# Two-step graph attention: keys and queries of step 1 made pair by pair inside step 0

### Which function is being tuned?

```python
h = relu(layernorm(x)); S = adj + eye(n)               # n = 3327, D = 256
Rf = S / S.sum(1, keepdims=True); Rb = S / S.sum(0)[:, None]
Xf, Xb, Xa = h, h, h; Z = 0
for s in range(2):
    Q, K = Xa @ W1, Xa @ W3                            # 64 columns each
    logits = Q @ W2 @ K.T                              # n x n
    A = softmax(logits kept to each row's top 0.9 of probability)   # nucleus
    Xf, Xb, Xa = Rf @ Xf, Rb @ Xb, A @ Xa
    Z = Z + Xf @ U1[s] + Xb @ U2[s] + Xa @ U3[s]
return x + layernorm(h + Z) * gamma + beta
```

### What does the change do?

Only step 0 keeps its preparation at the head. In step 0 the output phase turns both tiles first and makes the pair's keys and queries for step 1 from the turned `xs` (`keys_and_queries`); ScalarE rounds them, TensorE subtracts the rounded part in PSUM by a product with minus the identity (`remainders`), ScalarE copies the remainders into a second key array, and the queries are stored. In slot GROUPS - 1 of step 0 TensorE makes six of the seven logit chunks of both tiles of step 1's first pair; the seventh follows in slot GROUPS, whose exponentials ScalarE takes there. The column sums stand in that slot too, and the scaling of `feat` follows in step 1's first slot, where the graph product waits for it tile by tile. VectorE adds `part` inside the first window instead of after the collections. ScalarE's slots are written out in a line instead of a loop, `junk` is an 8-bit array, and the scratch for software DMA is set to 1024.

```diff
-BF16 = mybir.dt.bfloat16
+F8 = mybir.dt.float8e4
-        kt = sb("kt", [P, NP], F32R)
+        kts = [sb(f"kt{s}", [P, NP], F32R) for s in range(2)]
+        kt_next = kts[1].rearrange("p (t n) -> p t n", n=P)
+        kq_hi_s = [sb(f"kqh{a}", [P, 2 * P], F32R) for a in range(TILES)]
+        q_lo_s = [sb(f"kql{a}", [P, P], F32R) for a in range(TILES)]
+        minus = [sb(f"minus_{x}", [P, P], F32R) for x in "kq"]
-        junk = sb("junk", [P, NP], BF16)
+        junk = sb("junk", [P, NP], F8)
...
+        EDGE = NC * per_tile(1, 0)
+        EDGE_ORDER = [(a, k) for a in range(TILES) for k in range(NC - 1)] + [(a, NC - 1) for a in range(TILES)]
+        EDGE_EARLY = TILES * (NC - 1)
+        eb = e[1]
...
 # SyncE
+                    if step == 0 and solve and not begin:
+                        for a in range(TILES):
+                            sp.wait_ge(kq_stored[a], 32)
+                            load_queries(a, 1, 0)
+                        load_slab(0, 0, 1, 0)
+                        load_slab(0, 1, 1, 0)
...
+                                if a == TILES - 1:
+                                    store_queries(g - 1)
...
 # TensorE: the preparation, and its waits, leave the head of step 1
-                pe.wait_ge(h_ready if step == 0 else xa_loaded, NT if step == 0 else 16)
-                if step:
-                    pe.wait_ge(op_copied, per_tile(1, 0))
-                    pe.wait_ge(gr_ready, per_tile(1, 0))
-                src = xa if step else feat
...
-                pe.wait_ge(prep_lo, NC * (step + 1))
-                if step:
-                    pe.wait_ge(xb_ready, NT)
...
+                            if step == 0:
+                                wait(pe, kq_copied, 2 * TILES * (g - 1) if not isinstance(g, int) or g >= 2 else 0)
...
+                    def edge_logits(m):
+                        a, k = EDGE_ORDER[m]
+                        if k == 0:
+                            pe.wait_ge(q_loaded[a], 32 * (GROUPS + 1))
+                        pe.wait_ge(lg_copied, EDGE + m - 1)
+                        product(lg[m % 2], qh[a], ql[a], kts[1], *CHUNKS[k])
+                    def keys_and_queries(a):
+                        t = per_tile(0, g - 1, a)
+                        i = a % 2
+                        pe.wait_ge(tr_copied, entries_before(0, g - 1) + TILES * PASSES + a + 1)
+                        if begin:
+                            pe.wait_ge(lg_copied, NC * per_tile(0, g + 2) - (TILES - 1 - a))
+                        else:
+                            pe.wait_ge(lg_copied, EDGE if solve else EDGE + EDGE_EARLY)
+                        for x, weights in enumerate((w3s, w12)):
+                            for d in range(DH):
+                                last = pe.matmul(lg[a][:, x * P:(x + 1) * P], weights[:, d, :], pt[i][:, (2 + d) * P:(3 + d) * P],
+                                                 start=x == 0 and d == 0, stop=False, skip_group_check=True)
+                        last.then_inc(kq_done, 1)
+                    def remainders(a):
+                        pe.wait_ge(kq_rounded, per_tile(0, g - 1, a) + 1)
+                        for x in range(2):
+                            last = pe.matmul(lg[a][:, x * P:(x + 1) * P], minus[x][:, :], kq_hi_s[a][:, x * P:(x + 1) * P],
+                                             start=False, stop=x == 1, skip_group_check=True)
+                        last.then_inc(kq_split, 1)
...
 # the output phase; turn: transposes of gr and xs, project: the products into op
+                        if step:
+                            for a in range(TILES):
+                                turn(a)
+                                project(a)
+                        elif begin or solve:
+                            for a in range(TILES):
+                                turn(a)
+                            keys_and_queries(0)
+                            project(0)
+                            keys_and_queries(1)
+                            remainders(0)
+                            project(1)
+                            remainders(1)
+                        else:
+                            for a in range(TILES):
+                                turn(a)
+                            for a in range(TILES):
+                                keys_and_queries(a)
+                            for a in range(TILES):
+                                remainders(a)
+                            pe.wait_ge(kq_copied, 2 * NT)
+                            for m in range(EDGE_EARLY, TILES * NC):
+                                edge_logits(m)
+                            for a in range(TILES):
+                                project(a)
+                    if step == 0 and solve and not begin:
+                        pe.wait_ge(kq_copied, 2 * TILES * (GROUPS - 1))
+                        for m in range(EDGE_EARLY):
+                            edge_logits(m)
...
+                                if step and not solve and a == 0:
+                                    pe.wait_ge(xb_ready, first + blocks)
...
 # ScalarE
+                    def round_kq(a):
+                        act.wait_ge(kq_done, per_tile(0, g - 1, a) + 1)
+                        wait(act, kq_stored[a], 32 * (g - 1))
+                        act.activation(kq_hi_s[a][:, :], lg[a][:, 0:2 * P], ACT.Copy).then_inc(kq_rounded, 1)
+                    def copy_remainders(a):
+                        t = TILES * (g - 1) + a
+                        act.wait_ge(kq_split, t + 1)
+                        act.activation(kt_next[:, bass.ds(t, 1), :].rearrange("p t n -> p (t n)"), lg[a][:, 0:P],
+                                       ACT.Copy).then_inc(kq_copied, 1)
+                        act.activation(q_lo_s[a][:, :], lg[a][:, P:2 * P], ACT.Copy).then_inc(kq_copied, 1)
...
+                        elif begin or solve:
+                            for a in range(TILES):
+                                copy_bank(base + a, a % 2, 4)
+                            round_kq(0)
+                            copy_out(0)
+                            round_kq(1)
+                            copy_remainders(0)
+                            copy_out(1)
+                            copy_remainders(1)
+                        else:
+                            for a in range(TILES):
+                                copy_bank(base + a, a % 2, 4)
+                            for a in range(TILES):
+                                round_kq(a)
+                            for a in range(TILES):
+                                copy_remainders(a)
+                            for m in range(EDGE_EARLY, TILES * NC):
+                                copy_edge(m)
+                            act.wait_ge(probed, PROBE_PASSES * rounds(1, 1))
+                            for a in range(TILES):
+                                exponential(1, 0, 1, a)
+                                copy_out(a)
+                    if step == 0 and solve and not begin:
+                        for m in range(EDGE_EARLY):
+                            copy_edge(m)
+                    if step and begin and not solve:
+                        act.wait_ge(ratio_ready, 1)
+                        act.wait_ge(gr_copied, NT)
+                        act.wait_ge(part_ready, NT)
+                        for t in range(NT):
+                            act.activation(feat[:, t, 0:D], feat[:, t, D + 1:2 * D + 1], ACT.Copy,
+                                           scale=ratio[:, t:t + 1]).then_inc(xb_ready, 1)
+                        act.wait_ge(xb_ready, NT)
...
 # VectorE
+                        if first and end and step == 0:
+                            finish(step, g)
                         if first and begin:
                             dve.wait_ge(e_ready, per_tile(step, g + 1, TILES))
                             together(first_guess())
...
+                        if step:
+                            finish(0, GROUPS)
                         for p in range(EARLY[step]):
                             probe(p, 1 - par, e[1 - par])
...
-                        if end:
-                            finish()
+                        if end and step:
+                            finish(step, g)
                         window(True)
...
                     elif end:
-                        finish()
+                        for a in range(TILES):
+                            edge_max(a, 0)
+                        ratios()
+                        for a in range(TILES):
+                            edge_max(a, 1)
...
-    nc = bacc.Bacc("TRN2", target_bir_lowering=False, num_devices=1)
+    nc = bacc.Bacc("TRN2", target_bir_lowering=False, num_devices=1, dynamic_dma_scratch_size=1024)
```

More of the change, by code:

```diff
@@ L200, in gnn_program @@
         cols_added = [sem(f"cols_added{i}") for i in range(2)]
+        minus_ready = sem("minus_ready")
+        kq_done = sem("kq_done")
+        kq_rounded = sem("kq_rounded")
```

(186 more changed lines are left out.)

151 lines of the change are left out of this document (49 added, 102 removed).

### What does the profiler show before the change?

How to read it: one execution, slowest core, us unless ns; L and a number is a source line. 1 busy time by engine, 2 the same in 40 slices (tenths; PEclk the granted TensorE clock), 3 DMA queues, 4 the chain that set the end, 5 groups by cost and what they waited for, 6 DMA issues and landing times.

```text
span 2628.9 us, 31611 instructions
## 1 busy us (share of the span) xinstructions
PE 2112.5 (80%) x8594; PEld 1488.5 (57%) x8594; DVE 2048.6 (78%) x5675; ACT 1248.7 (47%) x1710; POOL 127.1 (5%) x171
## 2 busy tenths in 40 slices
PE   2759995989999989146898999595999999999555
PEld 1447774777777777033346646363565566566244
DVE  1388888778888877851688888888898889889883
ACT  3445553555555555014355665353655655655321
POOL 1010000000000000000000000000000000000001
PEclk9989997999999999568999999797999999999877
DMA  5443441554444433003220221111112211211100
GB/s 123 118 118 88 109 109 58 121 120 92 112 111 107 111 91 83 10 2 106 82 79 14 60 58 41 47 33 40 49 38 58 58 40 46 72 42 37 33 17 21
DMA packets 94434, 181.01 MB, mean 69 GB/s; under 512 B 8832, under 2 KB 54336, under 8 KB 94272
## 3 DMA queue, kind: packets, MB, share of 16 engines
q1 hardware_dynamic: 86784, 135.07, 17.7%
q0 software_dynamic: 7488, 44.31, 8.8%
HBM read 158.89 MB, written 20.45 MB: 68 GB/s over the span
## 4 chain that ended last, share of the span: by engine, by line
DVE 37%; PE 37%; issue 10%; DVEq 6%; ACT 5%; DMA 4%; SPq 0%; ACTq 0%; POOL 0%; POOLq 0%
PE ax L464 15%; PE sg L541 9%; DVE w L866 6%; DVE e L1161 5%; DVE found L1014 5%; DVE w L1010 3%; PE tr L444 3%; DVE negmax L820 3%; DMA slab<-in_adjt 3%; DVEq L805 2%; PE op L513 2%; PE lg L477 2%; PE lg L478 2%; ACT pt L607 1%; DVEq L1012 1%
## 5 line engine op out<-in xcount | busy, mean ns | idle before, releaser
L541 PE MATMUL sg<-feat,slab 128*128 128x257 f32 (+1 forms) x2704 | 898.3, 489 | 41.3 <-DMA slab<-in_adjt 41.2
L541 PEld LDWEIGHTS sg<-feat,slab 128*128 128x128 f32 x2704 | 508.5, 190 | 416.7 <-issue 320.4
L698 ACT ACTIVATE junk<-e,minus_t 128x3327 bf16<-128x3327 f32 x144 | 442.4, 3072 | 236.8 <-DVE minus_t L859 150.3
L444 PE MATMUL tr<-ident,e 128*128 128x128 f32 x1352 | 206.5, 280 | 271.4 <-DVEq L1179 155.5
L634 ACT ACTIVATE e<-lg 128x512 f32<-128x512 f32 (+1 forms) x364 | 204.0, 566 | 445.8 <-PE lg L478 445.2
L607 ACT ACTIVATE pt<-tr 128x512 f32<-128x512 f32 (+1 forms) x442 | 238.2, 556 | 292.2 <-PE tr L444 292.0
L464 PE MATMUL ax<-xa,pt 128*128 128x256 f32 x1352 | 337.4, 393 | 49.2 <-ACT pt L607 49.2
L444 PEld LDWEIGHTS tr<-ident,e 128*128 128x128 f32 x1352 | 171.1, 145 | 318.4 <-DVEq L1179 123.7
L464 PE MATMUL ax<-feat,pt 128*128 128x256 f32 x1352 | 328.9, 385 | 6.9 <-ACT pt L607 6.9
L866 DVE SCALAR_TENSOR_TENSOR w<-e,tx 128x3327 f32<-128x3327 f32 x84 | 309.5, 3684 | 7.6 <-issue 0.6
L464 PEld LDWEIGHTS ax<-xa,pt 128*128 128x128 f32 x1352 | 253.7, 197 | 86.7 <-ACT pt L607 36.1
(11 more groups left out here) (248 smaller groups left out, 1859.7 us busy)
## 6 DMA issues: line engine op xcount, KB each, us to landing
slab<-in_adjt SPq DMA_DIRECT2D x104, 448.0 KB, 3.4
xa<-in_adjt POOLq DMA_DIRECT2D x52, 832.0 KB, 8.6
slab<-in_adjt SPq DMA_DIRECT2D x104, 384.0 KB, 3.2
part_dram<-part SPq DMA_DIRECT2D x26, 256.0 KB, 4.0
part<-part_dram SPq DMA_DIRECT2D x26, 256.0 KB, 3.0
xa<-in_x SPq DMA_DIRECT2D x1, 3328.0 KB, 15.5
qh<-q_hi SPq DMA_DIRECT2D x52, 64.0 KB, 2.7
ql<-q_lo SPq DMA_DIRECT2D x52, 64.0 KB, 2.9
```

The source lines that it names most:

```text
L444: last = pe.transpose(tr[i][:, b * P:(b + 1) * P], s, ident[:, :])
L541: last = pe.matmul(dst, slab[p % 2][:, b, :], rhs, start=j == 0, stop=False)
L698: act.activation(junk[:, 0:N], es[a][:, 0:N], fn, bias=minus_t[:, a:a + 1], accum_out=into[:, a:a + 1]).then_inc(probed, 1)
```

### What were the times without the change?

| | |
|---|---|
| time, median of 3 runs | 2630.84 us (2630.23 to 2631.69) |
| the profiled execution's own time, its span | 2630.55 us, 2628.9 us |
| PE, PEld, DVE, ACT busy | 2112.5, 1488.5, 2048.6, 1248.7 us |
| chain that ended last, by engine | DVE 37%, PE 37%, issue 10%, DVEq 6%, ACT 5%, DMA 4% |
| mean granted TensorE clock | 0.929 of full speed |

### What was predicted before the run?

The prediction took the kernel between the steps as one chain, led by TensorE's preparation. From 2631 us it took 65 for the crossing and added 15 for step 0's output phase: 2581 us, range 2562 to 2604.

### Faster or slower?

The edit saved 2.5% of the run time.

The changed kernel takes 2564.76 us (median of 4 runs, 2562.45 to 2566.66) against 2630.53 us of the kernel before, measured beside it; the ratio is 0.9752, with a 95% interval of 0.974 to 0.9764. The profiled execution took 2566.66 us with a span of 2564.9 us, 64.0 us less than the span before. VectorE has 9.0 us less to do; TensorE and ScalarE have a little more, and the weight loads 15 us more. So most of the gain is not less work: nearly the same work lies in less time.

The account below looks back on a forecast made before the run.

Parts of the forecast that it names:

- That the stretch leaves the path, and where its ends come to lie: Between the steps: TensorE's preparation leaves the path; first exponentials end near 1203 us, graph product starts near 1207.
- The two microseconds for a slow clock: Step 1's first graph product, starting 65 us earlier, loses about 2 us to a slow clock.
- The crossing's sum of 65 us: Between step 0 and step 1: the graph product starts 65 us earlier and the crossing gains about 65 us.
- Step 0's price of 15 us: Step 0's output phase: added TensorE work, less waiting saved, costs 1.3 us on eleven or twelve pairs, 15 us.
- The way to the other side: TensorE-ScalarE handshakes in series, pushing slab loads too: 6 us on each of twelve pairs cancels the gain, 2638 us; slower 0.04.

### Why the prediction came out as it did

The main cause is the crossing between the steps. Before, TensorE waited after step 0's last output product for the ratios and the reload of `xa`, made all keys and queries anew, waited for the stored queries, and computed the first logits, 77.7 us until the first graph product of step 1: 17.8 us of waiting, 41.2 of preparation, 8.2 of waiting for the queries and 10.5 of logits. The wait for the queries stands in the profile before:

```profile
1262.35 0.77 PE L477 MATMUL lg<-kt,qh 128*128 128x512 f32 x1 [8.21 <-DMA ql<-q_lo]
```

Now keys and queries are made pair by pair in step 0, and twelve of the fourteen first logit chunks in TensorE's idle slot. From the last copy of step 0's attention output to the first one of step 1 the profile shows 147.8 us instead of 218.9, 71.2 us less. Step 0 pays 9.7 us for it.

**That the stretch leaves the path, and where its ends come to lie: right.** The forecast put the end of step 1's first exponentials near 1203 us and the start of its graph product near 1207, in the time of the kernel before. Measured were 1211.88 and 1216.92; less the 9.7 us that step 0 had lost by then, 1202.2 and 1207.2. Of the gain, the logits in the idle slot are 8 to 9 us: with all of them made behind the last attention the kernel took 2573.7 us, 8.9 us more. How the rest divides among the keys and queries, the column sums and the reload of `xa` was not tried.

**The two microseconds for a slow clock: about 2.8.** The forecast let step 1's first graph product lose 2 us to a slow clock. In the profile after, TensorE's granted clock was 0.77 of full speed from 1205 to 1217 us, where it waited for copies and scalings, 0.70 in the first 8 us of the graph product and 1.00 behind. These are averages over its two levels, 1.2 and 2.4 GHz. The product's first tile took 26.2 us from start to end, with 0.9 us of it a wait for a load, where the second took 22.5. The Trainium skill ("TensorE: Matmul & The Clock Gate", What's actually happening) has the throttled state as the default which activity releases. The trace agrees: in the profile before, the clock stood at 0.50 from 1205 to 1217 us, where TensorE waited for the reload until 1213, and at 1.00 from 1225 to 1232, in the midst of the preparation.

**The crossing's sum of 65 us: mis-sized, 71.2 us measured.** The forecast had the crossing gain 65 us. The step that failed is the last of that sum, from TensorE's times to the gain of the whole crossing. The forecast saw that VectorE would wait for the second pair's logits, but then took the sum from the graph product's start and TensorE's lost clock alone. Measured from the last copy of step 0, the start came 65.7 us earlier and the second pair's logits 62.0. What carries the gain on is VectorE's row maximum of these logits, and before the change VectorE came to it 9.1 us after the first tile's last logits: that slack had been lost time, and the change uses it up. The rows before had it, and the sum gave it no term. So TensorE gained 62.0 us at the logits, the row maximum 70.6 us, and the first copy of step 1's attention 71.2. Two runs show that the slack is gone and that TensorE ends the crossing now: with the graph product held back until all of `feat` was scaled, 8.0 us, the kernel took 2571.38 us, 6.6 us more, though VectorE's work was the same; with 7.5 us more work on VectorE it took 2565.59 us, 0.8 us more, and VectorE's wait for these logits fell from 7.93 to 0.47 us.

**Step 0's price of 15 us: mis-sized, 9.7 us measured.** The forecast counted 2.1 us of TensorE per pair for keys, queries and remainders, 25 us on twelve pairs, and 0.8 us per pair back because the second turn no longer waits between the products. With the keys and queries left out, step 0's last copy began 19.0 us earlier than in the changed kernel, and 9.3 us earlier than in the kernel before. So the work costs 1.6 us per pair, not 2.1, and the other edits give back 9.3 us. TensorE's own time was as forecast: from the first pair's copies in step 0 to those of the pair before the last it was busy 748.5 us with keys and queries and 724.6 without, 2.2 us for each of eleven pairs. The step that failed is that all of it was put on the path. In the output phase at 848 us of the profile after, the exponentials came 1.4 us later behind the attention's last copy than at the same pair without keys and queries. VectorE waits for these exponentials: in eleven slots of step 0 it stood 3.5 to 5.9 us for them, without keys and queries 2.0 to 4.4, in the kernel before 0.8 to 1.2.

That the 9.3 us come to 0.8 us per pair, as forecast, is in part luck. Only 0.6 us per pair agrees with the reordering; the 2.7 us in the slot in which VectorE works alone match its wait of 2.62 us for the copy of `part`, which is gone with the sum's move, an edit that the forecast's sum left out. How the 0.6 us divide among the reordered turns, the sum's move and the other edits was not tried. The 9.7 us themselves vary: in the profiles of three other kernels with the same output phases step 0 lost 6.6 to 8.3 us, which makes the work 1.3 to 1.6 us per pair.

One pair of the eleven took 4.2 of the 11.2 us that the changed kernel had lost by the last copy of the pair before the last, and 2.2 to 4.1 us in those three kernels; without keys and queries it took none. In its slot VectorE stood 5.21 us instead of 3.60 at a place where the profile shows no wait, and TensorE's first eight attention products took 3.68 us instead of 2.00. Why is open.

**What the forecast's sum did not have.** In the profiles the change gains 2.8 us more behind the last attention. Most of it is 2.4 us between the start of GpSimd's last operation and the end of the span, 5.3 us before and 2.9 after. The last output store does not explain it, as it landed 1.7 us after its issue in both profiles. GpSimd's closing drain, in which it ends its program, took 5.10 us before and 1.10 us after. Before, the span ended 0.2 us behind it; after, it was done 1.9 us ahead of the end, which SyncE's closing set (operation, count, shortest, median and longest in ns, first and last start, before and after):

```profile
L86 POOLq DRAIN  x1: 5100/5100/5100, 2623.5 to 2623.5; - x1
L86 POOLq DRAIN  x1: 1097/1097/1097, 2561.9 to 2561.9; - x1
```

All four other kernels with the change show 1.10 us too, while of the kernel before there is one profile. The edit that is nearest to GpSimd is the smaller scratch for software DMA, by which it issues the 52 loads of the column sums. It was not tried alone, so the cause stays open. The crossing's 6.2 us, step 0's 5.3 and these 2.8 make up the 14.3 us between the forecast of 2581 and the profiled execution's 2566.66 us; the median, 2564.76 us, lies 1.9 us lower.

**The way to the other side** was that the new handshakes between TensorE and ScalarE run one after the other at 6 us per pair, 72 us in all. In that same output phase the exponentials begin 1.0 us later than before, and all of step 0 lost 9.7 us, so it did not come.

### What carries over to other kernels?

Work that a stage makes anew from the whole result of the stage before can be made bit by bit where each part of that result comes into being: here it cost 1.3 to 1.6 us per pair and, with the logits moved into an idle slot, freed 71 us of a chain. What such work costs is not the busy time of the engine that does it, here 2.2 us per pair, but what it delays. When such a chain is shortened, look up at the point where the engines meet again how long each had stood there before; the slack of the one that came late to it is part of the gain, and the other is the next limit. A small sum that waits for another engine's copy can be put behind work that needs no one, above all in a slot in which its engine is alone; here a wait of 2.62 us went with it, though the move was not tried by itself.

### What was not expected of the hardware?

Scaling, reload and graph product meet at the new crossing. From 1217 to 1225 us the core's DMA engines were busy all the time (1.01 in the profile's rounding, 329 GB/s), for the reload of `xa` now falls on the graph product's own slab loads. One slab load issued in this stretch took 6.8 us to land, where loads of its size took 3.2 us in the median of the whole kernel, and TensorE waited 0.90 us for it. Windows of the profile after, whose columns are the stretch, its length, busy time with the number of instructions of PE, PEld, DVE, ACT and POOL, the granted clock, the DMA share and GB/s:

```profile
1205.00:1217.00 12.00, 4.63 (x9) 2.15 (x9) 4.71 (x12) 10.09 (x16) 0.00 (x0) 0.77 0.19 62
1217.00:1225.00 8.00, 8.00 (x14) 3.40 (x15) 7.24 (x16) 7.75 (x20) 0.00 (x0) 0.70 1.01 329
1225.00:1232.00 7.00, 6.10 (x15) 2.56 (x14) 6.69 (x9) 0.00 (x0) 0.00 (x0) 1.00 0.83 256
```
